# Gated-delta kernel: identity kept inside the X buffers by a masked copy, one inverse root for two norms, and a new order of the work on all engines

## What was changed

`Xm[0]` and `Xm[1]` start as copies of the identity, and Xe at levels 0 and 1 writes its product with a predicated copy under the mask, so that the rest of the buffer stays the identity; the matmuls by the identity in TL and UL go. A one-element memset and a semaphore of its own stand ahead of each such copy. The factor for q and the factor for o become one inverse root: VectorE forms its argument in two small instructions (`e1`, `e2` are constants), and GpSimd keeps one power. The addition of eps to `ksum` moves from GpSimd to VectorE, and the second multiplication of `xt` moves into VectorE's residual. The order of the calls on TensorE, ScalarE, VectorE and GpSimd changes, and `BANK_USES` with TensorE's.

```diff
-        def products(name, lv, part, lhs, rhs, base=None):
+        def products(name, lv, part, lhs, rhs):
             claim(pe, name, tau)
             o = ps(name)
-            if base is not None:
-                mm(o.rearrange("p (q c) -> p q c", c=BLK << lv), ident16[:], halves(base, lv, part),
-                   start=True, stop=False, skip_group_check=True)
             for h in range(H):
                 ins = mm(o[:, h * HP:(h + 1) * HP].rearrange("p (g c) -> p g c", c=BLK << lv), col(lhs)(h),
-                         halves(col(rhs)(h), lv, part), start=(base is None and h == 0), stop=(h == H - 1),
+                         halves(col(rhs)(h), lv, part), start=(h == 0), stop=(h == H - 1),
                          skip_group_check=True)
             ins.then_inc(made(name), 1)
...
         def TL(lv):
             if C:
                 TU(lv)
-                products(f"T{lv}", lv, 0, Um, xm(lv), Tm if BLK << lv < 32 else None)
+                products(f"T{lv}", lv, 0, Um, xm(lv))
         def UL(lv):
             if C:
                 if lv == NLV - 1:
                     TU(lv)
-                products(f"U{lv}", lv, 1, xm(lv), Um, Um if BLK << lv < 32 else None)
+                products(f"U{lv}", lv, 1, xm(lv), Um)
...
@@ tensor engine, order of the calls in one pass
         KS(0)
         X(1)
         project("K", 0, 1)
-        project("K", 1, 1)
         TL(1)
+        UL(1)
         QK(0)
-        UL(1)
         X(2)
         KS(1)
-        project("Q", 0, 0)
         TL(2)
         UL(2)
         QK(1)
         X(3)
-        QS(0)
-        UL(3)
         sub(0)
-        OT(0)
         project("V", 0, 2)
         sub(1)
+        UL(3)
+        project("K", 1, 1)
+        project("V", 1, 2)
         DA(0)
         DA(1)
-        QS(1)
+        QS(0)
         RS(0)
         RS(1)
+        OT(0)
+        sub(2)
+        DB(0)
+        QS(1)
+        project("Q", 0, 0)
+        sub(3)
+        DB(1)
+        PD(0)
         OT(1)
-        DB(0)
-        project("Q", 1, 0)
-        DB(1)
-        sub(2)
-        PD(0)
-        sub(3)
         PD(1)
         sub(4)
         SU(0)
         sub(5)
-        project("V", 1, 2)
+        project("Q", 1, 0)
+        QT(0)
+        sub(6)
         KT(0)
-        sub(6)
+        KT(1)
+        project("GT", 0, 3)
+        QT(1)
+        project("GT", 1, 3)
         SU(1)
-        QT(0)
-        QT(1)
-        project("GT", 0, 3)
-        project("GT", 1, 3)
         UB(0)
-        KT(1)
         attend()
         UB(1)
...
@@ vector engine
         if isinstance(tau, int) and tau == -1:
             v.memset(St, 0.0).then_inc(sem("state0"), 1)
-            for m in Xm:
-                v.memset(m, 0.0).then_inc(sem("state0"), 1)
+            for m in Xm[:2]:
+                v.tensor_copy(hv(m), ident16[:].rearrange("p (a c) -> p a c", a=1).broadcast_to([P, H, P])
+                              ).then_inc(sem("state0"), 1)
+            v.memset(Xm[2], 0.0).then_inc(sem("state0"), 1)
...
                 dve.wait_ge(sem("ksq"), a + 1)
                 wait(dve, sem("rk"), a)
                 v.tensor_reduce(ksum[:], hv(sq), AX.X, ALU.add).then_inc(sem("ksum"), 1)
+                dve.wait_ge(sem("ksum"), a + 1)
+                v.tensor_scalar(ksum[:], ksum[:], RMS_EPS, None, ALU.add).then_inc(sem("kpe"), 1)
...
             if C:
                 dve.wait_ge(sem("osq"), c + 1)
                 v.tensor_reduce(osum[:], hv(osq), AX.X, ALU.add).then_inc(sem("osum"), 1)
+                r = rsc[q][:]
+                dve.wait_ge(sem("qsum"), c + 1)
+                wait(dve, sem("sgr"), c - 1)
+                v.tensor_scalar(r, ssq[:, bass.ds(c, 1), :].rearrange("p a h -> p (a h)"), e1[:, 0:1], e2[:, 0:1],
+                                ALU.mult, ALU.add).then_inc(sem("ms_eps"), 1)
+                dve.wait_ge(sem("osum"), c + 1)
+                dve.wait_ge(sem("ms_eps"), c + 1)
+                v.scalar_tensor_tensor(r, osum[:], 1.0 / P, r, ALU.mult, ALU.add).then_inc(sem("ms"), 1)
...
                     last = "U3" if lv == 2 else f"U{lv}"
                     wait(dve, made("U"), at(last, c - 1))
                 s = BLK << lv
-                v.tensor_tensor(xm(lv).rearrange("p (h g c) -> p h g c", h=H, c=2 * s)[:, :, :, 0:s],
-                                ps(f"X{lv}").rearrange("p (h g c) -> p h g c", h=H, c=s),
-                                halves(mask[lv][:], lv, 0).rearrange("p (a g) c -> p a g c", a=1)
-                                .broadcast_to([P, H, HP // s, s]), ALU.mult).then_inc(read("X"), 1)
+                dst = xm(lv).rearrange("p (h g c) -> p h g c", h=H, c=2 * s)[:, :, :, 0:s]
+                src = ps(f"X{lv}").rearrange("p (h g c) -> p h g c", h=H, c=s)
+                keep = lambda m: (halves(m, lv, 0).rearrange("p (a g) c -> p a g c", a=1)
+                                  .broadcast_to([P, H, HP // s, s]))
+                if s < 32:
+                    wait(dve, sem("turn"), 2 * c + lv)
+                    v.memset(turn[:], 0.0).then_inc(sem("turn"), 1)
+                    ins = v.copy_predicated(dst, keep(mask[lv][:].bitcast(mybir.dt.uint16)), src)
+                else:
+                    ins = v.tensor_tensor(dst, src, keep(mask[lv][:]), ALU.mult)
+                ins.then_inc(read("X"), 1)
...
         def residual():
             if D:
                 dve.wait_ge(sem("att_made"), d + 1)
-                dve.wait_ge(sem("y"), 2 * d + 2)
+                dve.wait_ge(sem("y"), d + 1)
                 wait(dve, sem("xp_out"), 16 * d)
-                v.tensor_tensor(xpt[:], AUX, xt[:], ALU.add).then_inc(sem("xp_ready"), 1)
+                v.scalar_tensor_tensor(xpt[:], xt[:], tab[:, bass.ds(d, 1), 4 * H + 1:4 * H + 2].rearrange("p a k -> p (a k)"),
+                                       AUX, ALU.mult, ALU.add).then_inc(sem("xp_ready"), 1)
         Xe(0)
+        qsum()
         N(0)
-        on()
         N(1)
         Xe(1)
         R(0)
-        qsum()
         Xe(2)
         Pme(0)
         R(1)
         Xe(3)
         Pme(1)
-        ksum_()
+        on()
         scan()
         r16e(0)
         r16e(1)
         Dbe(0)
+        ksum_()
         Dbe(1)
         Oe(0)
         Oe(1)
...
@@ gpsimd
                 pool.wait_ge(sem("x_in"), 16 * d + 16)
                 mean_r = tab[:, bass.ds(d, 1), 4 * H:4 * H + 2].rearrange("p a k -> p (a k)")
                 g.tensor_tensor(xt[:], xt[:], mean_r[:, 0:1].broadcast_to([P, P]), ALU.subtract).then_inc(sem("y"), 1)
-                pool.wait_ge(sem("y"), 2 * d + 1)
-                g.tensor_tensor(xt[:], xt[:], mean_r[:, 1:2].broadcast_to([P, P]), ALU.mult).then_inc(sem("y"), 1)
...
         def rke():
             if A:
-                pool.wait_ge(sem("ksum"), a + 1)
-                g.tensor_tensor(ksum[:], ksum[:], keps[:], ALU.add).then_inc(sem("kpe"), 1)
                 pool.wait_ge(sem("kpe"), a + 1)
                 g.tensor_tensor(rk[:], ksum[:], mhalf[:, 0:H], ALU.pow).then_inc(sem("rk"), 1)
...
         def rchain():
             if C:
-
-                o = small[q]
-
-                def step(ins, k):
-
-                    ins.then_inc(sem("r_chain"), 1)
-                    pool.wait_ge(sem("r_chain"), 3 * c + k)
-                pool.wait_ge(sem("s_chain"), 4 * c + 4)
-                pool.wait_ge(sem("osum"), c + 1)
-                step(g.tensor_tensor(o[:, 3, :], o[:, 2, :], osum[:], ALU.mult), 1)
-                step(g.tensor_tensor(o[:, 3, :], o[:, 3, :], keps[:], ALU.add), 2)
-                step(g.tensor_tensor(o[:, 4, :], o[:, 3, :], mhalf[:, 0:H], ALU.pow), 3)
-                g.tensor_tensor(o[:, 4, :], o[:, 4, :], o[:, 1, :], ALU.mult).then_inc(sem("r"), 1)
+                pool.wait_ge(sem("ms"), c + 1)
+                g.tensor_tensor(rsc[q][:], rsc[q][:], mhalf[:, 0:H], ALU.pow).then_inc(sem("r"), 1)
...
         def sgre():
             if C:
                 pool.wait_ge(sem("r"), c + 1)
                 pool.wait_ge(read("GT"), at("GT", c, 1))
-                g.tensor_tensor(hv(osq), hv(gbuf[q]), bch(small[q][:, 4, :]), ALU.mult).then_inc(sem("sgr"), 1)
-
...
-        def schain():
-            if C:
-
-                def sstep(ins, k):
-                    ins.then_inc(sem("s_chain"), 1)
-                    pool.wait_ge(sem("s_chain"), 4 * c + k)
-                o = small[q]
-                pool.wait_ge(sem("qsum"), c + 1)
-                sstep(g.tensor_tensor(o[:, 0, :], ssq[:, bass.ds(c, 1), :].rearrange("p a h -> p (a h)"),
-                                      keps[:], ALU.add), 1)
-                sstep(g.tensor_tensor(o[:, 0, :], o[:, 0, :], mhalf[:, 0:H], ALU.pow), 2)
-                g.tensor_tensor(o[:, 1, :], o[:, 0, :], krt[:], ALU.mult)
-                sstep(g.tensor_tensor(o[:, 2, :], o[:, 0, :], kinv[:], ALU.mult), 3)
-                sstep(g.tensor_tensor(o[:, 2, :], o[:, 2, :], o[:, 2, :], ALU.mult), 4)
```

(69 more changed lines are left out.)

## The program it belongs to

```python
def rms_norm(x): return x * rsqrt(mean(x * x, axis=-1) + EPS)
def l2norm(x):   return x * rsqrt(sum(x * x, axis=-1) + EPS)

h = rms_norm(layernorm(x))
q, k = l2norm(silu(h @ Wq)), l2norm(silu(h @ Wk))      # per head
v = silu(h @ Wv); beta = sigmoid(h @ Wb)
alpha = exp(-exp(A_log) * softplus(h @ Wa + dt_bias))
# for every token t, per head, S is 128 x 128:
S = S * alpha_t
S = S + k_t (outer) (v_t - k_t S) * beta_t
o_t = (q_t S) * DK ** -0.5
o = rms_norm(o) * o_norm_w * silu(h @ Wg)
x = x + o @ Wo
```

## Baseline

| | before |
|---|---|
| time, median of 3 (lowest to highest) | 2386.63 us (2386.37 to 2388.53) |
| profiled execution: time / span | 2386.97 us / 2385.0 us |
| TensorE matmul busy, share of the span | 2203.8 us, 92% |
| VectorE / ScalarE / GpSimd busy | 76% / 67% / 79% |
| mean granted TensorE clock | 0.98 |

### One profiled run, no edit

One profiled execution on the slowest core, in us unless ns is written; L12 is line 12 of the kernel. 1 busy time (PEld: TensorE's weight loads), 2 busy tenths in 40 slices (PEclk: granted clock), 3 DMA queues, 4 the chain that ended last, 5 costly groups with the idle time before them and its releaser, 6 DMA issues. The chain is left out here.

```text
span 2385.0 us, 71088 instructions
## 1 busy us (share of the span) xinstructions
PE 2203.8 (92%) x24726; PEld 1861.9 (78%) x24726; DVE 1805.9 (76%) x3495; ACT 1587.0 (67%) x3210; POOL 1895.0 (79%) x1681
## 2 busy tenths in 40 slices
PE   6279999999999999999999999999999998588598
PEld 6158888888888888888888888888888887477354
DVE  7647777777777777777777777777777776477798
ACT  2557777777777777777777777777777774366375
POOL 5379888888888888888888888888888884344487
PEclk9989999999999999999999999999999999799799
DMA  6010000000000000000000000000000000233132
GB/s 203 23 32 14 25 24 24 24 24 24 24 24 26 26 30 27 25 24 24 24 24 24 24 24 24 24 24 24 24 24 24 24 23 6 70 106 93 53 92 84
DMA packets 117090, 88.93 MB, mean 37 GB/s; under 512 B 6601, under 2 KB 108113, under 8 KB 117042
## 3 DMA queue, kind: packets, MB, share of 16 engines
q1 hardware_dynamic: 108434, 84.12, 11.6%
q10 hardware_dynamic: 8448, 4.20, 0.6%
q0 software_dynamic: 160, 0.02, 0.0%
HBM read 67.07 MB, written 21.23 MB: 37 GB/s over the span
## 5 line engine op out<-in xcount | busy, mean ns | idle before, releaser
L669 PE MATMUL bank<-arena 128*128 128x128 f32 (+1 forms) x7168 | 934.7, 275 | 2.1 <-ACT arena L905 0.8
L669 PEld LDWEIGHTS bank<-arena 128*128 128x128 f32 (+1 forms) x7168 | 806.9, 178 | 20.0 <-DVE arena L1121 1.2
L905 ACT ACTIVATE arena<-bank 128x512 f32<-128x512 f32 (+1 forms) x768 | 422.7, 595 | 264.7 <-PE bank L700 184.8
L905 ACT ACTIVATE arena<-bank,wun 128x512 f32<-128x512 f32 x512 | 345.7, 689 | 30.3 <-POOL arena L1324 26.7
L1188 DVE TENSOR_TENSOR arena<-bank,mask 128x512 f16<-128x512 f32 x256 | 177.0, 692 | 150.7 <-PE bank L691 148.4
L691 PEld LDWEIGHTS bank<-arena 128*128 128x128 f16 x5632 | 233.9, 98 | 58.7 <-issue 2.4
L691 PE MATMUL bank<-arena 128*128 128x64 f16 x5632 | 258.9, 193 | 2.8 <-ACT arena L905 2.1
L700 PE MATMUL bank<-ident,arena 128*128 128x128 f32 x1536 | 226.1, 277 | 37.7 <-ACT arena L905 17.8
L700 PEld LDWEIGHTS bank<-ident,arena 128*128 128x128 f32 x1536 | 173.1, 142 | 55.3 <-issue 22.0
L995 ACT CAST Tp<-bank 128x64 f16<-128x64 f32 x384 | 82.7, 215 | 192.3 <-PE bank L736 192.3
L913 ACT CAST arena<-bank 128x512 f16<-128x512 f32 x256 | 150.9, 590 | 46.2 <-PE bank L691 46.2
(11 more groups left out here) (289 smaller groups left out, 5462.0 us busy)
## 6 DMA issues: line engine op xcount, KB each, us to landing
alb<-scratch_al SPq DMA_DIRECT2D x64, 512.0 KB, 4.0
arena<-in_L_attn_x SPq DMA_DIRECT2D x8, 512.0 KB, 3.9
scratch_hT<-arena ACTq DMA_DIRECT2D x16, 256.0 KB, 6.9
hT<-scratch_hT SPq DMA_DIRECT2D x64, 64.0 KB, 3.7
xt<-in_L_attn_x SPq DMA_DIRECT2D x64, 64.0 KB, 1.8
scratch_xp<-xpt SPq DMA_DIRECT2D x64, 64.0 KB, 1.5
arena<-in_L_attn_x SPq DMA_DIRECT2D x16, 256.0 KB, 2.8
arena<-scratch_xp SPq DMA_DIRECT2D x16, 256.0 KB, 3.4
```

Source lines behind the costliest of these rows:

```text
L669: ins = mm(ps(name, f)[:, j * P:j * P + P], lhs(h), rhs(h), start=(j == 0), stop=(j == HH - 1), skip_group_check=True)
L905: a_.activation(hh(dst, f), ps(name, f), func, scale=scale).then_inc(read(name), 1)
```

## Measured

Faster: a run takes 3.0% less time than it did.

The changed kernel takes 2316.22 us (median of 4 runs, 2315.86 to 2318.02) against 2387.18 us for the kernel before beside it (4 runs): a ratio of 0.9703, 95% interval 0.9691 to 0.9715, 71 us less. The forecast was 2325 us within 2295 to 2365.

The account below looks back on a forecast made before the run. TensorE was taken to set the pace in the middle stage. From 2386.6 us, minus 56 for the identity matmuls, minus 19 for waits, plus 13 for the level 1 mask, came about 2325 us, between 2295 and 2365.

Parts of the forecast that it names:

- four matmuls by the identity a pass: On TensorE, each holds it 0.22 us until the next product; removing them saves 0.88 us per pass, about 56 us.
- off the path: GpSimd loses a power, small steps and the ksum addition of 2.139 us; that alone buys nothing, but values come earlier.
- a net 6 us from the new order: Order of calls: 19 us gained from waits that go, against 13 us given back at the mask of level 1.
- waits that go: Bubbles such as the one ahead of the transpose, estimated at 0.3 us a pass, 19 us saved.
- a wait that comes: Level 1: only three K projection matmuls of about 0.22 us cover the 0.692 us mask; 0.2 us a pass, 13 us lost.
- The wait ahead of the transpose: 0.28 us idle on ScalarE should go, since sub, V and K now lie between X(3) and its results' use.
- The slower rival: Predicated copy at levels 0 and 1 costs three times the masked product: 134 us more, about 2465 us; slower given chance 0.10.

## Afterwards

### Why the prediction was right

**The main cause is the work taken from TensorE: four matmuls by the identity a pass.** TensorE was busy in 554.62 of 560 us of the middle stage before the change, so the forecast counted 0.22 us for each, 56 us over 64 passes. The masked copy alone, in the old order and with the old norms, gave 50 us (2387.3 to 2337.3 us); the changed kernel with those matmuls put back lost 50.8 us (2316.2 to 2367.0 us). Both show the same price from opposite sides. It is a little less than 56 us. The matmuls took 0.86 us of a pass; without them a pass in the old order shrank by 0.80 us, with small new delays between TensorE's starts whose cause is not shown, and in the new order by 0.81 us, because the copy of level 1 starts later than the masked product and TensorE waits 0.40 instead of 0.35 us for it.

**GpSimd was off the path, as forecast.** Taking the second root, the small steps and the addition to ksum from it, in the old order, left the pass at 29.35 us and gave 2.9 us in all, although it was busy in 489 of 560 us before and in 423 after. High occupancy was no limit, because what TensorE needed of it came early enough.

**The forecast of a net 6 us from the new order came short, and this is the term that was mis-sized:** with the norms, the order brought 20 us. The forecast put 19 us on waits that go and 13 us on a wait that comes. The wait that went, ahead of a transpose, was 0.42 us a pass, 27 us; the one that came, at TL(1) for the copy of level 1, is 0.40 us, 26 us. They nearly cancel.

The wait ahead of the transpose went for another reason than the forecast gave, so that this part came out near its size by luck. The forecast saw it covered by the work that now lies between X(3) and the use of X(3)'s results. But the transpose uses none of them: it waited for its PSUM bank, which held half of the Q projection until ScalarE had read it (the reading ended at 1020.35 us, the transpose started at 1020.50). In the new order the transpose takes another bank, and that one has been read in time.

The forecast put 0.2 us on the new wait, from 0.69 us for the copy and about 0.66 us for the three projections that cover it. It left out that the copy starts only once X(1)'s last matmul is through, 0.41 us after the first projection started in the pass read, and that the successor follows 0.06 us behind the copy's end.

The trace points to a term that the forecast did not have: a float32 group that starts behind a short float16 matmul loses time. The mean distance between the first two matmuls of a float32 product is 0.193 us behind 8- or 64-column ones, 0.165 us behind 128-column ones, and 0.112 us behind 512-column or float32 ones; transposes, float32 too, lose only some 0.03 us. Before there were 10 products of the first kind and 1 of the second in a pass, now 6 and 4. That is 10 x 0.081 + 0.053 = 0.86 us before and 6 x 0.081 + 4 x 0.053 = 0.70 us now, 0.16 us or some 10 us over 64 passes. A sum of the distances bears it out. With the matmuls gone (0.86), the wait gone (0.42), the wait come (0.40), a smaller one at TL(2) (0.03) and these starts (0.16), the pass should be 1.01 us shorter; it is 1.01. With the matmuls put back and the wait at TL(1) at 0.35, the same sum gives 0.20 us; that kernel's pass is 29.15 us, 0.20 us shorter than before. So 13 of the order's 20 us lie in the steady passes; the others lie outside them and were not traced. No run changes these starts alone.

The total of 2325 us came within 9 us of 2316 because two errors partly cancel: the matmuls gave some 6 us less than forecast, and the order with the norms some 14 us more.

**The slower rival did not happen.** It needed a predicated copy three times as dear as the masked product; 688 ns against 692 ns is the same.

The new wait also shows that a gap in such a pass cannot simply be filled. With the second half of the K projection put back in front of TL(1), and its reading on ScalarE moved up with it, the wait went, and the kernel became 12 us slower (2328.6 us): the result of that projection then kept one of the seven banks until ScalarE came to it, UL(2) waited 0.35 us for that bank, and DA, the first product with the finished inverse, which the projection had covered, waited 0.23 us.

### What to carry to other kernels

Where one engine works without gaps at the full clock, count the instructions that leave it by the distance between starts, and expect nearly that much; a high busy share on another engine is no evidence that it limits. A constant added by a matmul each time can instead live in the buffer, if a predicated copy leaves it there at the price of the masked product. When the order changes, price every new neighbour: what covers each wait, which bank is held and until when its reader comes to it, and what kind of matmul stands ahead of a float32 group.

### What the hardware showed

A float32 product pays about 0.08 us for starting behind 8- or 64-column float16 matmuls. Its weight load takes 0.192 us in the trace, and float16 ones 0.098 us. An explanation that fits is that a 64-column matmul, 0.029 us from start to start, is too short to hide the load: behind 128-column ones, 0.056 us from start to start, the loss is smaller by just the difference (0.029 + 0.193 = 0.222 us and 0.056 + 0.165 = 0.221 us), and transposes, whose loads take 0.14 us, lose less. No run isolates it. The Trainium skill, "TensorE: Matmul & The Clock Gate", section "Weight-path perf modes — Fast Weight Load (FWL) and DoubleRow", says that the fast weight load is on only where the type is not float32; the 0.192 and 0.098 us agree.

A GpSimd addition on 128 x 8 elements took 2.14 us on average in the kernel before, while another addition of eps of the same size took 0.20 us (L1316). The timeline of the kernel before shows the short one, and the long one beside VectorE's scan:

```profile
1005.29 0.20 POOL L1316 TENSOR_TENSOR small<-small,keps 128x8 f32<-128x8 f32 x1
...
1021.17 2.28 DVE L1201 TENSOR_TENSOR_SCAN arena<-alb,bI 128x1024 f32<-128x1024 f32 x1
1021.33 2.11 POOL L1288 TENSOR_TENSOR ksum<-ksum,keps 128x8 f32<-128x8 f32 x1 [0.43 <-DVE ksum L1115]
```

It began during the scan and ended with it, at 1023.44 against 1023.45 us, and so it did in all 64 passes, to 0.01 us. The Trainium skill, "SBUF — State Buffer", section "SBUF: two separate sides", says that VectorE and GpSimd share a pair of ports under a lock that is held for the whole instruction, and that a VectorE instruction with two SBUF inputs takes it against a GpSimd instruction that reads SBUF; these rows agree.

On VectorE the same addition took 0.172 us. In the old order that only moved the delay: with the norms alone changed, the power that follows the addition met the scan, and took 3.67 us where it takes 1.64 us in the kernel before and in the changed one.

```profile
1021.95 2.29 DVE L1213 TENSOR_TENSOR_SCAN arena<-alb,bI 128x1024 f32<-128x1024 f32 x1
1022.00 3.67 POOL L1299 TENSOR_TENSOR rk<-ksum,mhalf 128x8 f32<-128x8 f32 x1 [3.65 <-DVE ksum L1119]
```

It is the new order, with the reduction to ksum behind the scan, that keeps the two apart. Off TensorE's path neither delay nor relief was worth time in a pass.
